# Scanning the odd units of a selective scan with one instruction for both channel groups

## What was changed

The two scans of an odd unit, one for each channel group, become one scan over both groups laid end to end, as in the even units. It waits for the inputs of both groups, and raises the semaphore by 2 when it ends, where each scan raised it by 1. The first decay of each group of the odd units is already 0 before the change. Units 7, 15 and 23 are changed in the same way, and their states go to a tile in SBUF as before.

```diff
-            def scan_by_tile(i):
+            def scan_both(i):
                 dve.wait_ge(s["decay"], i + 1)
                 if i in POOL_CH[1:]:
                     dve.wait_ge(s["ch_p"], pool_products(POOL_CH[POOL_CH.index(i) - 1]))
-                for e in range(PD):
-                    dve.wait_ge(s["dbu_p"], PD * (i // 2) + e + 1)
-                    v.tensor_tensor_scan(state_of(i)[:, e, :], decay_in(i)[:, e, :], inputs_in(i)[:, e, :], 0.0,
-                                         ALU.mult, ALU.add).then_inc(s["scan"], 1)
+                dve.wait_ge(s["dbu_p"], PD * (i // 2 + 1))
+                to, factors, added = (x.rearrange("p d t -> p (d t)") for x in (state_of(i), decay_in(i), inputs_in(i)))
+                v.tensor_tensor_scan(to, factors, added, 0.0, ALU.mult, ALU.add).then_inc(s["scan"], PD)
 
...
             for i in range(1, LAST + 1):
                 if on_pe(i):
-                    scan_by_tile(i)
+                    scan_both(i)
                     if i not in POOL_CH:
                         product(i)
```

## What the kernel has to compute

```python
def _selective_scan(u, delta, A, Bm, Cm, Dv):
    deltaA = jnp.exp(jnp.einsum('bld,dn->bldn', delta, A))
    deltaB_u = (delta * u)[..., None] * Bm[:, :, None, :]
    ...
    def step(h, t):
        dA_t, dBu_t, C_t = t
        h = dA_t * h + dBu_t
        return (h, jnp.einsum('bdn,bn->bd', h, C_t))
    _, ys = lax.scan(step, h0, (dA, dBu, Ct))
    ...
    return y + u * Dv
```

## Baseline

| | before |
|---|---|
| time, median of 3 runs | 249.66 us (247.69 to 252.47) |
| the profiled execution | 247.29 us |
| its span, slowest core | 245.5 us (cores 236.3 to 245.5) |
| PE busy | 215.0 us, 88% |
| DVE busy | 183.8 us, 75% |
| ACT busy | 154.6 us, 63% |
| POOL busy | 114.6 us, 47% |
| odd scans, L932 | 32 instructions of 128x512, median 1.2 us |
| even scans, L923 | 15 instructions of 128x1024, 2.28 us |

### Its profile

The page is one execution under the profiler, slowest core; times in us unless marked ns, Lnnn a source line. Parts: engine busy times, 40 slices in busy tenths (PEclk is TensorE's granted clock), DMA queues, the critical chain, the costliest instruction groups (busy, mean ns, idle before and its releaser), DMA issues.

```text
span 245.5 us, 3459 instructions; the slowest of 8 cores (236.3 to 245.5 us)
## 1 busy us (share of the span) xinstructions
PE 215.0 (88%) x1300; PEld 125.1 (51%) x1300; DVE 183.8 (75%) x249; ACT 154.6 (63%) x235; POOL 114.6 (47%) x70
## 2 busy tenths in 40 slices
PE   8596789999999999986879984999975999989992
PEld 7452243211287687445444741654643576638772
DVE  4239796969866555598959999866899879977443
ACT  3266487999726953699599954848643524404890
POOL 3049337700003003039299995869577894330300
PEclk9799799999999999997999999599997699999999
DMA  6999400000000000589991000000000000000003
GB/s 134 301 321 290 105 15 0 3 0 1 3 0 4 0 0 3 90 205 167 223 304 51 0 4 0 0 0 0 4 0 0 0 3 0 3 0 0 0 3 85
DMA packets 8690, 14.24 MB, mean 58 GB/s; under 512 B 2944, under 2 KB 5760, under 8 KB 8160
## 3 DMA queue, kind: packets, MB, share of 16 engines
q1 hardware_dynamic: 8672, 14.00, 22.5%
HBM read 13.41 MB, written 0.59 MB: 57 GB/s over the span
## 4 chain that ended last, share of the span: by engine, by line
PE 51%; DVE 21%; DMA 12%; issue 7%; ACT 3%; POOL 3%; SPq 1%; DVEq 0%; POOLq 0%
DMA arena<-bc_rows 8%; PE ps L1232 6%; PE ps L1059 5%; DVE ps L932 5%; DVE arena L923 5%; PE ps L1208 5%; PE ps L1348 5%; PE ps L1370 4%; DMA wqkv<-in_w_qkv 3%; PE ps L1114 3%; PE ps L1079 3%; PE ps L1086 3%; PE ps L1313 3%; PE ps L1028 3%; PE ps L1400 2%
## 5 line engine op out<-in xcount | busy, mean ns | idle before, releaser
L434 POOL TENSOR_TENSOR arena<-arena 128x1024 f32<-128x1024 f32 x16 | 38.7, 2418 | 18.4 <-DVE arena L923 18.4
L427 POOL TENSOR_TENSOR arena<-qk,arena 128x1024 f32<-128x1024 f32 x15 | 36.6, 2442 | 10.1 <-DMA arena<-bc_rows 4.8
L600 ACT ACTIVATE ps<-h_lo,vec 128x511 f32<-128x511 f32 x32 | 20.8, 683 | 27.3 <-DVE arena L923 27.2
L932 DVE TENSOR_TENSOR_SCAN ps<-arena,ps 128x512 f32<-128x512 f32 x26 | 30.4, 1209 | 8.1 <-PE ps L1348 5.9
L923 DVE TENSOR_TENSOR_SCAN arena<-ps,arena 128x1024 f32<-128x1024 f32 x15 | 34.2, 2280 | 0.6 <-ACT ps L600 0.6
L543 ACT ACTIVATE arena<-ps 128x1536 f32<-128x1536 f32 (+1 forms) x22 | 30.3, 1416 | 3.7 <-PE ps L1208 3.1
L1370 PE MATMUL ps<-arena,quarter 64*64 64x512 f32 x192 | 25.5, 630 | 1.5 <-POOL arena L434 1.4
L1348 PE MATMUL ps<-arena,xa 128*128 128x128 f32 x128 | 19.2, 313 | 8.7 <-DVE qk L941 4.6
L366 POOL TENSOR_TENSOR xb<-xb,rows 128x1024 f32<-128x1024 f32 x2 | 4.7, 2350 | 45.7 <-ACT xb L461 30.4
L1348 PEld LDWEIGHTS ps<-arena,xa 128*128 128x128 f32 x128 | 18.0, 223 | 12.8 <-issue 8.6
L1348 PE MATMUL ps<-arena,xn 128*128 128x128 f32 x128 | 17.5, 295 | 5.1 <-DVE arena L941 3.4
(11 more groups left out here) (163 smaller groups left out, 401.2 us busy)
## 6 DMA issues: line engine op xcount, KB each, us to landing
arena<-bc_rows SPq DMA_DIRECT2D x4, 1024.0 KB, 24.4
arena<-bc_rows SPq DMA_DIRECT2D x1, 1280.0 KB, 20.5
h_hi<-in_w1t SPq DMA_DIRECT2D x1, 1024.0 KB, 12.1
h_lo<-in_w2t SPq DMA_DIRECT2D x1, 1024.0 KB, 15.0
wqkv<-in_w_qkv SPq DMA_DIRECT2D x1, 768.0 KB, 7.8
xa<-in_x SPq DMA_DIRECT2D x2, 256.0 KB, 2.8
arena<-in_rope SPq DMA_DIRECT2D x1, 512.0 KB, 8.6
parts<-in_parts SPq DMA_DIRECT2D x1, 512.0 KB, 9.5
```

What stands on the lines that cost most here:

```text
L427: g.tensor_tensor(*du_times_b(i), ALU.mult).then_inc(s["dbu_g"], 1)
L434: g.tensor_tensor(*state_times_c(i), ALU.mult).then_inc(s["ch_p"], 1)
L600: ins = a.activation(decay_in(i)[:, e, 1:SEQ], delta[:, d, 1:SEQ], ACT.Exp, scale=aneg[:, d, n:n + 1])
L932: v.tensor_tensor_scan(state_of(i)[:, e, :], decay_in(i)[:, e, :], inputs_in(i)[:, e, :], 0.0, ALU.mult, ALU.add).then_inc(s["scan"], 1)
```

## A guess before measuring

It took VectorE as almost back to back in the scan, mostly waiting for TensorE's odd inputs where it stops. Dependence 1 us plus group 1 wait 2.6 us, about 3.5 us with the saved overlap included, gave 253.0 us (250.3 to 256.5).

## On the chip

Run time went up by 1.7%.

The change makes the kernel slower: ratio 1.017, 95% interval 1.010 to 1.024, or about 4.3 us on 249.66 us.

A forecast was written before the change was run, and what follows sets the result against it.

The forecast's parts named there:

- Saving on VectorE: In the odd units' scans: one scan hands over after 2.19 us, the pair after 2.23 us; 0.6 us saved over 16 units.
- The product of group 0 now depends on the whole scan: Odd units with a product on VectorE: it starts after 2.28 us and a semaphore; 0.1 us each, about 1 us.
- The scan waits for group 1: Units waiting for TensorE's inputs: the scan starts 0.8 us later, nearer 1.2 us after idle; 2.6 us in sum.
- three places: Near 136, 172 and 198 us: the shifts reckoned to reach the end, 3 x 0.85 = 2.6 us.
- That only units which already waited would be hit: Odd units' scans: the later start hits every unit that waits for TensorE, six by the waits (8.5 us).
- TensorE's clock: TensorE's inputs after an idle stretch: they take 3.75 us, and the shift of the scan is nearer 1.2 us.
- The other side of the forecast: Six waits on TensorE: its backlog absorbs later starts; saved overlap and 16 fewer dispatches leave 249 us; faster by over 2%: 2%.

## Looking back

### Why the prediction was right, and where its terms were off

**The cause.** The scan runs through 32 units; for an odd one TensorE makes the inputs of two channel groups, and VectorE scans them and multiplies the states by C (the product). The joined scan cannot start before TensorE has made the inputs of both groups, and that wait is the larger part of the loss; the smaller is that the first product now waits for the whole scan. The traces before and after (medians of the cores) place 4.0 us of it. The wait adds 0.9 us behind the inputs of unit 7, 0.9 us behind those of unit 17 (in both the scan starts 2.08 us after its inputs begin, against 1.16 us) and 0.8 us from unit 23 to 25 (4.4 to 5.2 us). The dependence of the product adds 0.2 us at unit 11, 0.6 us from unit 17 to 23 (18.2 to 18.8 us) and 0.6 us from unit 25 to 31 (16.8 to 17.4 us). Runs with one part of the edit bear it out. With two scans kept and only the wait added, the spans of the undisturbed cores grew by 3.3 us; with only the longer dependence of the product added, by 1.4 us. With the scans joined only in the nine units that TensorE delivers late, the spans grew by 3.8 us; only in the seven ready ones, by 0.7 us (their stage from unit 11 to 31 alone grew by 2.1 us, 1.1 us of it between units 13 and 15, where TensorE was longer at the lower clock). The change itself costs about 4.3 us. Each of these differences has an error of about 0.5 us, and they need not add up: in the wait alone and in the nine late units, 1.2 and 1.1 us are a lower clock of TensorE at unit 23 that most cores do not show after the change. So the order of the two parts is shown, and their exact shares are not.

**Forecast: 253.0 us (250.3 to 256.5), slower, within 2%.** Measured 1.017 times 249.66 us, which is 254.0 us. The direction, the mechanism and the range held; whether the loss is under 2%, the interval of 1.010 to 1.024 leaves open. The sum of 3.5 us (its terms, 1 and 2.6 us, make 3.6) was short by some 0.8 us, which is within that interval too; the one term that the runs show to be too small is the dependence.

**Saving on VectorE, forecast next to nothing.** Right. One scan over both groups hands over to an independent instruction after 2.19 us, the pair after 2.23 us. The Trainium skill, page "VectorE: DVE Perf Modes", section "The DRAIN you can't avoid", says that after each instruction the next does not start until the pipe is empty, but that one which is not held starts earlier. The trace agrees with the second: the next instruction starts 0.08 us before the pair ends (pair of 2.31 us, successor after 2.23 us). The section "Rules for kernel authors" of the same page of the Trainium skill advises to minimize the count of instructions; here 16 fewer freed 0.7 us of busy time and no more, and the measurement decides.

**The product of group 0 now depends on the whole scan, forecast 0.1 us a unit and 1 us in all.** The mechanism was right, the size too small. Scan to product is 2.41 us after the change, against 2.23 us: 0.18 us a unit, and 0.21 us on the whole round of two units (three rounds from unit 25 to 31 grew by 0.63 us). With the dependence alone it is 2.45 us and 1.4 us on the span. The forecast had only the difference between 2.28 and 2.23 us and guessed at the semaphore. The section "The DRAIN you can't avoid" of the Trainium skill's page "VectorE: DVE Perf Modes" measures that a semaphore after each of eight copies adds nothing. The independent successor here fits that, as it starts before a scan that raises a semaphore has ended (2.19 us); one that waits for the result starts 0.22 us later (2.41 us after the start of a joined scan).

**The scan waits for group 1, forecast 0.8 us a unit, 2.6 us in three places.** Right in size and in places. Unit 25's scan starts 2.09 us after its inputs begin on the profiled core, against 1.16 us, 0.93 us more. The forecast's three places were units 7, 17 and 25 (near 136, 172 and 198 us). At units 7 and 17 the scan starts 0.92 us later behind its inputs, and from unit 11 to 17 the growth is 1.1 us (20.45 to 21.56 us), with 0.2 us of the dependence in it; from unit 23 to 25 it is 0.8 us (4.4 to 5.2 us). Together this is 2.6 us. Where the inputs ran at the lower clock the forecast had 1.2 us: unit 23's scan, on the three cores where they did, starts 3.6 to 3.9 us after they begin, against 2.56 us, 1.0 to 1.3 us more.

That only units which already waited would be hit did not hold: units 3, 13 and 23 had no wait for their inputs on the profiled core, and now have one. The early units lost most, 2.0 us at unit 1 and 3.0 us at unit 5. Little of that reaches unit 7, as its inputs come behind the landing of the spread rows and the convolution: they begin 25.0 us after unit 0's scan before and 25.8 us after, while the cores of the kernel before differ by 6 us among themselves. With the wait alone they begin at 25.0 us though unit 5 was 2.7 us late. Of the 1.5 us that unit 11 is late after the change, the 0.9 us of unit 7 are explained, and the rest lies within that scatter.

**TensorE's clock, left out of the sum as an effect.** The forecast took the 3.75 us that the inputs need at the lower clock as given. But later scans lengthen TensorE's idle times and change where the clock falls. Unit 3's inputs, after 3.37 us of idle time in place of 2.00 us, took 3.57 us in place of 2.02 us, 1.8 times as long, at a granted clock of 0.54 in place of 1.00: most of the stretch lay at the lower of the two levels, 1.2 and 2.4 GHz. They were slow on three of eight cores before and on all eight after. The Trainium skill, "TensorE: Matmul & The Clock Gate", section "Part 1: The HAM clock gate (the "warmup" mystery)", says that the gate sets the clock by how busy the array has been recently; the trace agrees. With seven matmuls put into that idle time the inputs took 2.0 us and unit 5 began 3.0 us earlier, but only 0.4 us of it was left at unit 31. So the clock makes the cores differ and lengthens single waits, and isn't the main cause of the loss.

**The other side of the forecast,** that TensorE's backlog would absorb the later starts, holds in two stretches only. Ahead of unit 7 the early loss goes, as said. From unit 13 to 17 TensorE sets the pace: the inputs of the two begin 16.2 us apart both before and after, so the late scans of 13 and 15 cost nothing. Behind unit 17 TensorE waits for VectorE again (1.5 us ahead of unit 19's inputs, 0.4 us before), and there the 0.9 us count.

**A third effect of the edit** was in neither the forecast nor a run of its own: after units 7, 15 and 23 TensorE may begin the inputs of group 0 two units on only when the whole scan is done, where the first half was enough. The traces after show little room for it: the inputs of units 17 and 25 have no idle time ahead of them, and unit 7 to 9 takes 4.6 us (median) in both kernels.

### What to carry to other kernels

Before two instructions on the critical engine are joined, compare start to start with the next instruction, not their lengths: two that overlap at their ends leave almost nothing to save. Then look at both ends of the joined one: it starts with the last of its inputs and releases its first consumer with its last result. Where the producer delivers in the same two pieces and is just in time, that costs a whole piece of the producer (0.9 us here) at each wait; join only where both pieces are surely there, and even there expect the dependence's cost, here about 0.2 us a unit.

### What the runs showed of the hardware

- An instruction of VectorE that needs the result of the one ahead of it, signalled by a semaphore, started 0.22 us later than one that doesn't: 2.41 us after the start of a scan of 128x1024 (210.10 to 212.51 us on the profiled core), against 2.19 us (207.91 to 210.10 us).
- A later start on another engine can halve TensorE's speed for a stretch: the same 16 recorded matmuls took 2.02 us after 2.00 us of idle time (granted clock 1.00) and 3.57 us after 3.37 us (0.54). An idle time of 3.03 us went either way, 2.02 us on one core and 3.75 us on another in the same execution.
- The costs of waits do not simply add: with the wait alone, and with subsets of units joined, TensorE's clock fell in other places than after the whole change, so that the scan stage of a part (64.0 us from unit 11 to 31 with nine units joined) could be longer than that of the whole (63.0 us).
